# GNN layers' aggregation stages: tiles made ahead, weight pieces spread, biases folded into matmuls, low parts of the later weights made by GpSimd

**Trace summary.** The page is one execution under the profiler, slowest core; times in us unless marked ns, Lnnn a source line. Parts: engine busy times, 40 slices in busy tenths (PEclk is TensorE's granted clock), DMA queues, the critical chain, the costliest instruction groups (busy, mean ns, idle before and its releaser), DMA issues. The chain is left out here.

```text
span 2041.9 us, 32762 instructions
## 1 busy us (share of the span) xinstructions
PE 1850.8 (91%) x9905; PEld 1691.2 (83%) x9905; DVE 1272.6 (62%) x2242; ACT 775.9 (38%) x1487; POOL 374.7 (18%) x337
## 2 busy tenths in 40 slices
PE   7999989999999999997988888978999888999986
PEld 5885789978988888986888886978979888989985
DVE  6876577669577767957773464557524875243345
ACT  1434245445444544633442222233312443233221
POOL 1000033114104312403111122024200311020012
PEclk9999899999999999998999899988999999999998
DMA  3653112711541261123222033121002222021032
GB/s 93 162 151 102 61 31 69 151 39 39 113 111 34 71 146 42 51 104 103 87 71 85 27 107 101 56 62 42 27 14 79 86 82 81 0 71 40 2 100 92
DMA packets 105470, 152.47 MB, mean 75 GB/s; under 512 B 46373, under 2 KB 69065, under 8 KB 104587
## 3 DMA queue, kind: packets, MB, share of 16 engines
q1 hardware_dynamic: 96875, 119.61, 19.6%
q0 software_dynamic: 8480, 31.49, 7.1%
HBM read 113.34 MB, written 37.74 MB: 74 GB/s over the span
## 5 line engine op out<-in xcount | busy, mean ns | idle before, releaser
L2245 PE MATMUL ps<-p_hi,h_hi 125*128 125x418 f32 x840 | 286.0, 369 | 50.9 <-ACT p_hi L1193 17.8
L2245 PE MATMUL ps<-p_hi,h_lo 125*128 125x418 f32 x840 | 278.2, 360 | 0.0
L2312 PE MATMUL ps<-h_hi,p_hi 125*125 125x384 f32 (+1 forms) x800 | 204.2, 358 | 59.1 <-DVE p_lo L1733 51.9
L2245 PE MATMUL ps<-p_lo,h_hi 125*128 125x418 f32 x660 | 237.2, 359 | 0.0
L2187 PE MATMUL ps<-w_hi,ys_hi 128*125 128x384 f32 x600 | 207.6, 346 | 18.2 <-ACT ys_hi L1055 9.1
L2245 PEld LDWEIGHTS ps<-p_hi,h_hi 125*128 125x128 f32 x840 | 162.5, 194 | 69.2 <-DVE p_lo L1733 17.9
L2312 PEld LDWEIGHTS ps<-h_hi,p_hi 125*125 125x125 f32 x800 | 146.8, 195 | 76.2 <-DVE p_lo L1733 43.2
L1182 ACT ACTIVATE tb<-tb,s 125x418 f32<-125x418 f32 (+1 forms) x234 | 134.4, 583 | 197.3 <-DVE tb L1719 197.1
L2187 PE MATMUL ps<-w_lo,ys_hi 128*125 128x384 f32 x600 | 206.6, 344 | 0.0
L2187 PE MATMUL ps<-w_hi,ys_lo 128*125 128x384 f32 x600 | 205.8, 343 | 0.0
L845 POOL TENSOR_TENSOR acc<-acc,tb 125x418 f32<-125x418 f32 x135 | 165.3, 1224 | 204.6 <-DVE tb L1726 196.7
(11 more groups left out here) (199 smaller groups left out, 3495.6 us busy)
## 6 DMA issues: line engine op xcount, KB each, us to landing
c_in<-counts_dram SPq DMA_DIRECT2D x180, 102.1 KB
mask_in<-masks_dram SPq DMA_DIRECT2D x60, 305.2 KB
ws<-in_L_gnn_W_dram SPq DMA_DIRECT2D x46, 384.0 KB, 3.2
c_in<-counts_dram SPq DMA_DIRECT2D x200, 61.0 KB
heads_dram<-add POOLq DMA_DIRECT2D x30, 375.0 KB, 5.8
y_dram<-ev POOLq DMA_DIRECT2D x30, 375.0 KB, 4.5
ev<-y_dram SPq DMA_DIRECT2D x30, 375.0 KB
ev<-in_x_dram SPq DMA_DIRECT2D x20, 375.0 KB
```

The source lines that it names most:

```text
L2245: last = pe.matmul(ps[:, first_bank(fb, c) + f, 0:TW], h_view((h_hi, h_lo)[a], width)[:, s, f * 128:(f + 1) * 128], (p_hi, p_lo)[b][:, s % ...
L2312: last = pe.matmul(ps[:P, bank + 2 * r + j, 0:w], (p_hi, p_lo)[a][:, s % RING, r * P:(r + 1) * P], h_view((h_hi, h_lo)[b], D)[:, s, j * HA ...
```

**Old kernel.**

| | before |
|---|---|
| time, median of 3 | 2048.82 us (2046.35 to 2053.62) |
| the profiled execution's time, its span | 2043.68 us, 2041.9 us |
| PE busy | 1850.8 us (91%) |
| DVE busy | 1272.6 us (62%) |
| ACT busy | 775.9 us (38%) |
| POOL busy | 374.7 us (18%) |
| mean granted clock of TensorE | 0.963 of full |
| matmuls of `across` with high P, with low P (L2245) | 840, 660 |
| matmuls of `along` with high P, with low P (L2312) | 800, 400 |

**Computes.**

```python
x = layernorm(x + L0(x))   # GAT 4 heads x 512, ELU, GAT to 768
x = layernorm(x + L1(x))   # GCN
x = layernorm(x + L2(x))   # GAT, ReLU, GAT
x = layernorm(x + L3(x))   # GCN, ReLU, GCN

# GAT: h = x @ W; e = leaky_relu((h@a_s)[src] + (h@a_d)[dst]); softmax over the edges of dst
#      out[dst] = sum alpha * h[src] + b
# GCN: h = x @ W; out[dst] = sum dinv[src]*dinv[dst] * h[src] + b
```

**Patch.** Nine things, all but the last in the stages behind the heads:

1. `product` makes the first five tiles of the following aggregation beside its last blocks (`MADE`), and the two last blocks of `h` are waited for only at the last two tiles.
2. The six weight pieces are made at given tile steps over several chunks (`ALONG_STEPS`, `ACROSS_STEPS`), each by ScalarE (high) and GpSimd (low); the loads of pieces 2 to 5 follow five steps behind pieces 0 to 3.
3. GCN: TensorE waits for a tile's low part only inside the branch that uses it.
4. No bias additions by GpSimd. GCN: two more rows of the last tile and of `h` hold the square root of the degree and the bias, in a high and a low part, loaded by DMA. L2's second product starts with a matmul of a row of ones and the bias. L0's bias is the start value of the sums in DRAM.
5. Of the last chunk's work, normalising stands at the start of the next product and turning behind its second block on ScalarE.
6. TensorE turns a finished chunk at step 5 (GAT) or 6 (GCN) of the next one, not 8.
7. `across` of L2 makes the row of sums inside the last tile's matmuls.
8. Loops over chunks and blocks of ScalarE, VectorE, GpSimd and the synchronous queue are written out.
9. At the start, the biases and the roots of the degrees are split and stored in DRAM.

```diff
-SPLIT_AT = 2
 SUMS_AT = 2
-TURN_AT = 8
+TURN_AT = {"gat": 5, "gcn": 6}
+MADE = {"gat": RING - 1, "gcn": RING}
+ALONG_STEPS = {"gat": (5, 7, 9, 12, 22, 32), "gcn": (4, 6, 9, 19, 29, 39)}
+ACROSS_STEPS = {"gat": (5, 7, 9, 18, 20, 27), "gcn": (4, 6, 8, 10, 12, 14)}
+LOAD_AT, LOAD_LATER = 4, 5
...
+        def loads_at(steps, following):
...
+            return {LOAD_AT: (0, 1), **{steps[k - 2] + LOAD_LATER: (k,) for k in range(2, KD)}}
...
@@ the synchronous queue, along @@
-                hold(sp, res_ready, 2 * n["c2"])
-                last_bias = (L0_b2, L1_b, L2_b2, L3_b2)[layer]
-                sp.dma_start(bias_row[:], last_bias.rearrange("(a f) -> a f", a=1).broadcast_to([P, D])
-                             ).then_inc(bias_in, 16)
+                if kind == "gcn":
+                    for i in range(2):
+                        sp.dma_start(h_tall[i][P:P + 2, (T - 1) * HW:(T - 1) * HW + D].bitcast(F32),
+                                     bias_dram[i, layer - 1:layer, :].broadcast_to([2, D])).then_inc(bias_in, 16)
...
-                counts(n, 0, 0, BW, 0, hook_weights(n, following))
-                with sp.Fori(1, NC2) as c:
-                    counts(n, c, 1, BW, c * BW, lambda s: residual(c) if s == 8 else None)
+                loads = loads_at(ALONG_STEPS[kind], following)
+
+                def hook(c, s):
+                    load_weights(n, loads, following, c, s)
+                    if c and s == 8:
+                        residual(c)
+                    if kind == "gcn" and s == (RING if c == 0 else T - 1):
+                        sp.wait_ge(tile_used, n["tile"] + c * T + RING)
+                        sp.dma_start(p_tall[P:P + 2, (T - 1) % RING, 0:BW].bitcast(F32), root_dram[:, c * BW:(c + 1) * BW]).then_inc(root_in, 16)
+
+                for c in range(NC2):
+                    counts(n, c, 1, BW, c * BW, lambda s: hook(c, s))
@@ GpSimd, along @@
-                residual(0)
-                for s in range(T):
-                    hook_weights(n, following, s)
-                with pool.Fori(1, NC2) as c:
-                    store(c - 1)
-                    residual(c)
-                store(NC2 - 1)
+                pieces = pieces_at(ALONG_STEPS[kind], following)
+                for c in range(NC2):
+                    for step_ in sorted(pieces):
+                        if c == 0 and step_ < 2 * T or c and (c + 1) * T <= step_ < (c + 2) * T:
+                            piece(n, *following, pieces[step_])
+                    store(c)
@@ ScalarE, product @@
+                def beside_(t):
+                    if t == 1:
+                        if beside != "scores":
+                            later_rest()
+                        input_whole(act, n)
...
+                    if beside == "scores" and t == 7:
+                        for s in range(MADE["gat"]):
+                            exp(n, s, then[1])
+                    if beside == "scores" and t == 8:
+                        for s in range(MADE["gat"]):
+                            high(n, s, then[1])
+                    if to_make(then, t) is not None:
+                        count_high(n, 0, t - RING, then[1])
@@ TensorE, product @@
+                    if then == ("gat", BW):
+                        pe.wait_ge(bias_in, 48)
                     for j in range(banks):
+                        if then == ("gat", BW):
+                            pe.matmul(ps[:P, product_bank(r, then) + j, 0:bw],
+                                      h_view(h_hi, D)[0:2, 0, D:D + 1].broadcast_to([2, P]),
+                                      bias_pair[:, j * bw:(j + 1) * bw], start=True, stop=False)
...
@@ TensorE, along (and likewise across) @@
+                        if first and s >= T - 2:
+                            pe.wait_ge(gemm_act, n["q"] + s - T + 3)
+                            pe.wait_ge(gemm_dve, n["q"] + s - T + 3)
                         pe.wait_ge(p_high, t0 + s + 1)
-                        pe.wait_ge(p_low, t0 + s + 1 + RING)
+                        if kind == "gat":
+                            pe.wait_ge(p_low, t0 + s + 1 + RING)
...
+                            if s == T - 1:
+                                pe.wait_ge(bias_in, 32 if layer == 1 else 80)
+                                pe.wait_ge(root_in, 16 * ((NC2 if layer == 3 else 0) + c + 1))
                             products(PASSES[0:1], s == 0, False)
                             with pe.If(low > 0):
+                                pe.wait_ge(p_low, t0 + s + 1 + RING)
                                 products(PASSES[2:3], False, False)
@@ TensorE, across @@
+                            if s == T - 1 and kind == "gat" and fb == KD and f == 2:
+                                row_of_sums(c)
```

More of the change, by code:

```diff
@@ L43 @@
 BW = 2 * P
+RING = 5
 NC2 = T // 2
@@ L448, in maxes_at, with pieces_at, to_make @@
             return [before + k for k in range(MAX_FIRST.get(t, 0))]
-        def in_chunk_0(following):
-            return following is not None and following[0] != "L0_W2"
+        def pieces_at(steps, following):
+            if following is None or following[0] == "L0_W2":
+                return {}
+            return {step: k for k, step in enumerate(steps)}
+        def loads_at(steps, following):
+            if following is None or following[0] == "L0_W2":
+                return {}
+            return {LOAD_AT: (0, 1), **{steps[k - 2] + LOAD_LATER: (k,) for k in range(2, KD)}}
+        def to_make(then, t):
+            return t - RING if then[0] == "gcn" and RING <= t < T else None
         def graph_blocks(eng, block):
@@ L721, in product_head, with product @@
                         piece(n, "L0_W2", hd, k)
-            def product(n, kb, width, beside, scale, hd, rest):
+            def product(n, kb, width, beside, scale, then, rest):
+                if then == ("gat", BW):
+                    hold(sp, w_dot, 2 * n["dot"] + 4)
+                    sp.dma_start(bias_pair[:].bitcast(F32), bias_dram[:, 1, :]).then_inc(bias_in, 16)
                 if beside == "scores":
@@ L734, in counts, with load_weights @@
                     hook(s)
[L736 to L740, removed]
-            def across(n, kind, fb, act, bias, following, eps):
-                counts(n, 0, 0, TW, 0, hook_weights(n, following))
-                with sp.Fori(1, NC1) as c:
-                    counts(n, c, 1, TW, c * TS, lambda s: None)
+            def load_weights(n, loads, following, c, s):
+                for k in loads.get(c * T + s, ()):
+                    piece(n, *following, k)
+            def across(n, kind, fb, act, bias, following, eps):
+                if fb == KH:
+                    counts(n, 0, 0, TW, 0, lambda s: None)
+                    with sp.Fori(1, NC1) as c:
+                        counts(n, c, 1, TW, c * TS, lambda s: None)
+                    return
+                loads = loads_at(ACROSS_STEPS[kind], following)
+                for c in range(NC1):
+                    counts(n, c, 1, TW, c * TS, lambda s: load_weights(n, loads, following, c, s))
             def along(n, kind, layer, following, eps):
@@ L830, in product_last, with piece, sum_tiles @@
                     nc.gpsimd.memset(h_view(h_lo, D)[:, t, D:HW].bitcast(F32), 0.0).then_inc(ones_set, 1)
[L832 to L836, removed]
+            def piece(n, name, hd, k):
+                pool.wait_ge(w_high, 2 * n["wp"] + k + 1)
+                nc.gpsimd.tensor_tensor(w_place(1, name, k), ws[:, k % 2, :], w_place(0, name, k).bitcast(F32),
+                                        ALU.subtract).then_inc(w_low, 1)
+            def sum_tiles(n, c, hook=lambda s: None):
                 g, a = n["gat"] + c * T, n["acc"] + c * T
@@ L848, in across @@
             def across(n, kind, fb, act, bias, following, eps):
-                if kind == "gat":
-                    sum_tiles(n, 0, lambda s: hook_weights(n, following, s))
-                else:
-                    for s in range(T):
-                        hook_weights(n, following, s)
-                if kind == "gat":
-                    with pool.Fori(1, NC1) as c:
-                        sum_tiles(n, c, lambda s: None)
+                pieces = pieces_at(ACROSS_STEPS[kind], following)
+                if fb == KD and kind == "gat":
+                    for c in range(NC1):
+                        sum_tiles(n, c, lambda s: piece(n, *following, pieces[c * T + s]) if c * T + s in pieces else None)
+                elif kind == "gat":
+                    sum_tiles(n, 0)
+                    with pool.Fori(1, NC1) as c:
+                        sum_tiles(n, c)
+                else:
+                    for k in range(KD):
+                        piece(n, *following, k)
             def along(n, kind, layer, following, eps):
                 dest = out_blocks if layer == 3 else y_dram[layer]
[L861 to L866, removed]
                 def store(c):
@@ L1175, in columns, with tiles @@
```

(141 more changed lines are left out.)

229 lines of the change are left out of this document (130 added, 99 removed).

**Estimate beforehand.** TensorE was taken to bound the changed stages, through its idle time and the slow clock after it. Terms: 48 + 6 - 3.6 - 5 = 45 us less, so 2004 us, between 1982 and 2028.

**Outcome.** The edit saved 3.9% of the run time.

The changed kernel took 1968.71 us (median of 4, 1966.19 to 1971.01) against 2047.59 us for the kernel before on the same chip: ratio 0.961, 95% interval 0.9586 to 0.9634. That is 79 us less, where 45 us less was forecast (2004 us, 1982 to 2028). The profiled execution has a span of 1964.5 us.

What follows compares the result with a forecast made beforehand.

Steps and rivals of the forecast that it cites:

- the bias additions, called off the path: GpSimd's additions of bias to residual: said to be off the path, so leaving them out was given nothing.
- some 25 of the 44.5 us of waits for low parts in `along`: TensorE's waits from 1000 us on: about 14 us go by the moved wait, about 11 by tiles ahead and spread pieces.
- The slow clock after the pauses: TensorE's slow clock behind the pauses that go: an estimated 6 us more gained.
- Tiles made ahead and spread weight pieces: Five tiles made beside the product before, pieces over later chunks: about 11 us of low-part and 12 of high-part waits go.
- the first chunk of that GCN aggregation ran some 6 us long: First GCN aggregation: first result 36 us after its first weight piece, later chunks 18 us apart, read as 6 us long.
- The earlier row of sums: TensorE's waits for scaled output: the earlier row was to take 3 of the 7.3 us.
- The low part's wait moved inside the branch: GCN stages: the wait goes into a branch the earlier trace never took, so about 14 of the 44.5 us go.
- The 5 us set aside for renamed waits: Taken off the gain for waits that only change their name, as counts loads stay in the last aggregation.
- The last chunk's turning behind two product blocks: On ScalarE, at the next product: takes 8 of the 9.1 us TensorE waited for a product's first split input.
- Twenty bias matmuls: New TensorE work: twenty matmuls at a pitch of 0.18 us, costing 3.6 us.
- GpSimd's pieces fit between their steps: GpSimd's weight pieces, at 1.9 to 2.3 us each, were said to fit between their steps.
- The strongest case against the change: Queue stalls behind GpSimd's low parts, unrolled code adds pauses: 2 us in each of 26 chunks, 2056 us; slower 0.05.

**Why the prediction was wrong.**

The direction was right, the size was not: 45 us less was forecast, 79 us were measured.

**The main cause of the outcome.** TensorE stood idle 61 us less in the stages behind the heads and was busy 30 us less, mostly because its clock was granted fully for more of the time; 13 us were lost at the kernel's start. The largest part is the two GAT aggregations into rows (`along`), 132.6 and 132.4 us before, 117.7 and 116.3 after, 31 us in all. They had two brakes that overlapped. One: TensorE turned (transposed) a finished chunk only at step 8, the ninth of ten tile steps, of the next. ScalarE reached the copy of the turned chunk earlier and stood still. The timeline of ScalarE in the kernel before (start, us, instruction, idle time before it and what ended it):

```profile
1020.98 0.41 ACT L1193 ACTIVATE p_hi<-tb 125x250 fp32r<-125x250 f32 x1 [4.10 <-DVE tb L1726]
1024.48 1.61 ACT L954 ACTIVATE XT<-ps 128x375 f32 x4 [3.09 <-PE ps L2012]
```

ScalarE waited 3.09 us for the turning, and 4.10 us for VectorE just before. That 4.10 us is the other brake. GpSimd and VectorE in the same stretch:

```profile
1017.05 3.60 POOL L865 TENSOR_TENSOR ev<-ev,bias_row 125x768 f32<-125x768 f32 x2
```

```profile
1015.94 0.41 DVE L1726 SCALAR_TENSOR_TENSOR tb<-tb,c_in 125x250 f32<-125x250 f32 x1
...
1017.74 3.20 DVE L1726 SCALAR_TENSOR_TENSOR tb<-tb,c_in 125x250 f32<-125x250 f32 x1 [1.07 <-DMA c_in<-counts_dram]
```

An instruction of 0.41 us took 3.20 us and ended 0.3 us behind GpSimd's two additions (the sum of a residual and the bias). The Trainium skill, "SBUF — State Buffer", section "Who interferes with whom", says that a VectorE instruction with two inputs in SBUF contends with a GpSimd instruction that reads SBUF; the trace agrees, with 3.20 us for 0.41. Each of the four pairs of additions in the stage has one such instruction, of 2.8 to 3.4 us, 11.0 us above 0.41 in sum; with the additions left out VectorE was busy 11 us less there (87.3, not 98.5). No wait of VectorE or TensorE in the stage was ended by an addition, so it was the stretching and not a wait for the sums. Five tiles in the ring are some 12 us of TensorE's work (a GAT chunk of ten tiles took 23.3 us after), and the normalising of a chunk, the additions and the wait for the turning came one behind the other inside one chunk. Runs on the kernel before showed it: early turning alone made it 22 us faster and took 22.5 us off the two stages, no additions alone made it 21 us faster and took 16.9 us off them, and both together, in the change, which has more beside them, 31 us: less than the sum. On the changed kernel additions put back alone cost nothing, late turning alone 5 us, and both together 12 us, 8.5 and 7.9 us of them in the two stages as profiled. What of the 14.9 and 16.1 us a stage that last run does not give back (6.4 and 8.2 us) was not separated; the additions there were a lighter form of the originals, and both brakes were never lifted together in the kernel before.

**The step that failed: the bias additions, called off the path, were given nothing.** They were the releaser of no TensorE wait in the profile, yet taking them out of the kernel before, with the load of the bias row, made it 21 us faster. They acted through VectorE's stretched instructions. The earlier step of turning, which the prediction did not price at all, was worth 22 us alone. The prediction gave the change some 25 of the 44.5 us of waits for low parts in `along`; 42 went, and 27 of the 44.5 had stood in these two GAT aggregations.

**The slow clock after the pauses, taken as 6 us.** The mechanism was right, the term mis-sized by a factor of five: TensorE was busy at half clock for 83.4 us before and 18.8 us after, worth 32 us, and its busy time fell by 29.6 us with 8.9 us of new matmuls in it. A pause, then the stretch behind it and a later one of the same product, in the kernel before (window, us, TensorE busy, ..., granted clock, DMA share, GB/s):

```profile
1102.30:1106.00 3.70, 3.68 (x12) 3.70 (x13) 1.69 (x2) 0.00 (x1) 0.00 (x0) 0.54 0.57 191
1106.00:1140.00 34.00, 34.00 (x195) 33.96 (x194) 9.32 (x10) 8.13 (x10) 3.69 (x2) 1.00 0.19 57
```

Behind a pause of 4.54 us twelve matmuls took 3.70 us at a clock of 0.54, near the lower level of 1.2 GHz; at the pace of the second row (34.00/195 = 0.174 us each) they take 2.1 us. One such pause costs 1.6 us on top of itself. The Trainium skill, "TensorE: Matmul & The Clock Gate", section "Part 1: The HAM clock gate", gives half and full rate as the only two states; the mean of 0.54 and the time of the matmuls (0.31 us each, then 0.174) fit that. The GCN aggregation of L1 with its product of scores ran at a mean clock of 0.92 before and 0.99 after: TensorE's busy time there fell from 103.7 to 97.2 us for the same number of matmuls.

**Tiles made ahead and spread weight pieces, 23 us for both.** Right in kind, too small. With the pieces pressed back into the first chunk the changed kernel was 20 us slower, in L2's GAT aggregation `across` (12.2 us) and in L1's GCN aggregation (8.6 us). The pieces alone were thus worth nearly what was given to both. That the first chunk of that GCN aggregation ran some 6 us long did not follow from the times that it was read from, a first result 36 us after the first piece and later ones 18 us apart. The tiles made ahead (five before a GCN aggregation, four before a GAT one) show in TensorE's pauses at the start of the five later aggregations: 3.29, 7.19, 4.48, 3.31 and 3.29 us before, 21.6 us in sum, and 1.5 us after. These pauses stayed gone with the pieces put back; the tiles themselves were not taken back by a run. The earlier row of sums was given 3 us; the waits for scaled output went from 7.3 to 5.1 us.

**The low part's wait moved inside the branch, 14 us.** Not seen. In the two GCN aggregations `along`, waits for low parts (17.5 us before) are gone, but those for high parts grew from 5.5 to 17.0 us. The 6.0 us less in all are no more than the two pauses of 3.29 us at their starts. With the weight pieces in the first chunk and that wait still moved, L1's GCN aggregation took 118.9 us, against 117.9 before. The wait was renamed: the loads of counts stand behind it in the last aggregation, 8 to 10 us each on the chain, which lost only 2.8 us. The 5 us set aside for renamed waits were too few; some 11 us were renamed. The old wait was not put back alone by a run.

**The last chunk's turning behind two product blocks, 8 of 9.1 us.** Right. Undone, the two products grew by 5.6 and 5.7 us, the pause of 3.89 us and the slow clock behind it.

**Twenty bias matmuls, 3.6 us at a pitch of 0.18 us.** Mis-sized, by a factor of three. The first matmuls of two groups in the product that has them, in the changed kernel:

```profile
1474.31 0.44 PE L2294 MATMUL ps<-bias_pair,h_hi 2*125 2x384 f32 x1
...
1478.01 0.43 PE L2294 MATMUL ps<-bias_pair,h_hi 2*125 2x384 f32 x1
```

A group of one bias matmul and 18 others takes 3.70 us; 18 alone, at 0.174 us, would take 3.14. That is an estimate of 0.56 us for each bias matmul, 11 us for the twenty. TensorE's busy time in this product rose from 71.8 to 80.7 us, but its idle time of 7.0 us went, so the product grew by only 1.9 us.

**GpSimd's pieces fit between their steps.** No wait of TensorE behind the heads was ended by them. They stretch VectorE too, though: beside a piece an instruction of 0.41 us took 2.07 us. The strongest case against the change was that the synchronous queue would stall behind these pieces and that the loops written out would add pauses. The queue's waits for them fell, from 230.1 us before to 24.0 us after, and from the first `along` on every stage but the product with the bias matmuls was shorter. The loops' form was not tried by itself.

**Not in the prediction at all: 13 us lost at the start.** The roots of the degrees are stored to DRAM, and VectorE waits for it before the first product. Waits of VectorE and of TensorE in the changed kernel from 190 to 225 us:

```profile
DVE ys_lo L1750 <- DMA root_dram<-root_parts: 9.3, 1, 9.3
```

```profile
PE ps L2263 <- DVE score L1722: 9.0, 1, 9.0
```

Two stores of 4.9 KB in single elements held TensorE 9.0 us. The rest, some 4 us, is that VectorE's work ahead of this point ended later, at 209.0 us and not at 202.5; what did that was not tried.

**What to carry to other kernels.**

Where a ring of tiles covers a stall, add up all stalls that fall into the same stretch on every engine that makes the tiles: one alone may be nearly free and still cost several us a stage beside the other, and removing either gives much of the gain (22.5 and 16.9 us here, 31 with the whole change in these two stages). An engine that releases no wait of the bottleneck can still be the brake: look for instructions whose duration varies, as 0.41 and 3.20 us for one shape, and what ran beside them. Price every pause of TensorE with the slow matmuls behind it (1.7 and 1.6 us behind pauses of 3.89 and 4.54 us here), and where a wait is moved, find the load or engine that stands behind it.

**What the runs showed of the hardware that was not expected.**

- A 125x250 VectorE operation with two tiles in SBUF took 3.20 us instead of 0.41 beside two GpSimd additions of 3.60 us in sum, and ended behind the second of them.
- Two DMA stores of 4.9 KB each, in elements of 4 bytes, kept the waiting VectorE for 9.3 us, while the weight loads of 384 KB in long rows landed within 3.5 us (median). Other loads were under way beside the stores.
- Over the late stages the matmuls at half clock cost 32 us more before than after, half as much as the idle time (61.3 us) that the change took away.
- A matmul of 2 rows by 384 columns at the head of a group of 18 with 128 rows lengthened the group by 0.56 us, where one of the 18 takes 0.174 us.
